# Scalars of the centring in SBUF, new orders ahead of the products, a held second cast, and a tail by column halves

### What does this kernel compute?

```
h = maximum(layernorm(x), 0)                    # x is 2048 x 256
h1 = h @ W_sa                                   # 256 x 256
scores = (h1 @ a_left)[:, None] + (h1 @ a_right)[None, :]
e = where(adj != 0, exp(-leaky_relu(scores, 0.01)), 0)      # adj is 2048 x 2048, of 0 and 1
x_a = (e / (sum(e, axis=1) + 1e-5)) @ h1
x_b = adj @ (h @ W_gcnb) + b_gcnb
attn_a = sigmoid(concat(adj @ h, h) @ Wa.T + ba)
attn_b = sigmoid(concat(adj @ h, h) @ Wb.T + bb)
out = x + sigmoid(attn_a * x_a + attn_b * x_b)
```

### Which lines change?

Twice the mean is stored with its sign turned, and the factor 2 that GpSimd multiplies by comes from SBUF, so the centring is a multiply and an add on every engine. ScalarE no longer turns the sign. The split of W_sa is shared by GpSimd and VectorE and comes after the second squares; some instructions of ScalarE and VectorE ahead of the products change places. GpSimd issues the second adjacency load once the first piece is turned, the third once the second is, and copies four tiles ahead in place of two. The reciprocal is taken of the product of both denominators. The last 256 rows are blended, squashed and finished in halves of 128 columns.

```diff
-    ARGUE, LEAK, SPLIT = 4, 3, 2
+    COPY, ARGUE, LEAK, SPLIT = 4, 4, 3, 2
...
+            nc.gpsimd.memset(two[:, :], 2.0).then_inc(two_ready, 1)
...
             def centre_tokens(*blocks):
                 g = blocks[0] // GROUP
+                pool.wait_ge(two_ready, 1)
                 pool.wait_ge(mean_ready, means_of(blocks[-1]) + 1)
...
-                    last = nc.gpsimd.tensor_scalar(xn[:, g % 2, b % GROUP, :], x_sb[:, b, :], 2.0, twice_mean[:, b:b + 1],
-                                                   ALU.mult, ALU.subtract)
+                    last = nc.gpsimd.tensor_scalar(xn[:, g % 2, b % GROUP, :], x_sb[:, b, :], two[:, 0:1],
+                                                   neg_twice_mean[:, b:b + 1], ALU.mult, ALU.add)
...
-            def split_w_sa():
+            def split_w_sa(c):
                 pool.wait_ge(w_sa_hi_ready, 1)
-                for c in range(DC):
-                    nc.gpsimd.tensor_tensor(w_sa_lo[:, c, :], w_sa_sb[:, c, :], w_sa_hi[:, c, :].bitcast(f32),
-                                            ALU.subtract).then_inc(w_sa_lo_ready, 1)
+                nc.gpsimd.tensor_tensor(w_sa_lo[:, c, :], w_sa_sb[:, c, :], w_sa_hi[:, c, :].bitcast(f32),
+                                        ALU.subtract).then_inc(w_sa_lo_ready, 1)
...
             add_squares(0)
-            split_w_sa()
             add_squares(1)
+            split_w_sa(0)
             pool.wait_ge(x_loaded[2], 16)
             load_piece(0)
             split_w_cat(0, slice(0, D))
             split_w_cat(1, slice(D, CAT))
             centre_tokens(7)
             add_squares(2)
-            pool.wait_ge(x_loaded[-1], 16)
-            load_piece(1)
             centre_tokens(8, 9)
             centre_tokens(10, 11)
             add_squares(3)
-            load_piece(2)
+            wait_piece(pool, 0)
+            load_piece(1)
+            take_adj(0)
             add_squares(4)
-            for n in range(SPLIT):
-                take_adj(n)
+            take_adj(1)
             centre_tokens(12, 13)
             centre_tokens(14, 15)
+            take_adj(2)
+            take_adj(3)
+            wait_piece(pool, TILES_A_PIECE)
+            load_piece(2)
             for n in range(ALL):
                 s, t = divmod(n, TILES)
                 if n % TILES_A_PIECE == 1 and piece(n) + 3 < PIECES:
                     load_piece(piece(n) + 3)
-                if n + SPLIT < ALL:
-                    take_adj(n + SPLIT)
+                if n + COPY < ALL:
+                    take_adj(n + COPY)
...
-                nc.scalar.activation(neg_twice_mean[:, 0:len(blocks)], twice_mean[:, blocks[0]:blocks[-1] + 1], ACT.Copy,
-                                     scale=-1.0).then_inc(neg_mean_ready, 1)
-                act.wait_ge(neg_mean_ready, 1)
...
+            hidden_hi(0)
             act.wait_ge(w_sa_loaded, 16)
             nc.scalar.activation(w_sa_hi[:, :, :], w_sa_sb[:, :, :], ACT.Copy).then_inc(w_sa_hi_ready, 1)
-            hidden_hi(0)
+            standard_deviation(0)
             act.wait_ge(w_sa_turned, 1)
             nc.scalar.activation(w_saT[:, :, :], w_saT_out[:, :].rearrange("p (k d) -> p k d", k=DC),
                                  ACT.Copy).then_inc(w_saT_ready, 1)
-            standard_deviation(0)
             hidden_hi(1)
...
-                nc.vector.tensor_tensor(twice_mean[:, blocks], stats[:, blocks, 1], stats[:, blocks, 4],
-                                        ALU.add).then_inc(mean_ready, 1)
+                nc.vector.scalar_tensor_tensor(neg_twice_mean[:, blocks], stats[:, blocks, 1], -1.0, stats[:, blocks, 4],
+                                               ALU.mult, ALU.subtract).then_inc(mean_ready, 1)
...
             hidden_lo(0)
+            split_w_sa(1)
             inverse_deviation(0)
...
             inverse_deviation(1)
-            h_low(0)
+            measure(4)
             dve.wait_ge(v_done, 1)
...
-            measure(4, 5)
+            measure(5)
             mean(2)
-            h_low(1)
+            h_low(0)
             measure(6, 7)
             mean(3)
+            h_low(1)
             h_low(2)
...
-                    nc.vector.tensor_scalar(den[:, i:i + 1], att_acc[s % 2][i][:, D:D + 1], DEN_EPS, None,
-                                            ALU.add).then_inc(den_ready, 1)
...
+                    nc.vector.scalar_tensor_tensor(den[:, r:r + 1], att_acc[s % 2][r][:, D:D + 1], DEN_EPS,
+                                                   one_plus[:, r, 0:1], ALU.add, ALU.mult).then_inc(den_ready, 1)
...
-                nc.vector.reciprocal(inv_den[:, r], den[:, r]).then_inc(inv_den_ready, 1)
...
-                nc.vector.tensor_tensor(att_scale[:, r], gate[:, r, 0], inv_den[:, r], ALU.mult).then_inc(att_scale_ready, 1)
+                nc.vector.reciprocal(att_scale[:, r], den[:, r]).then_inc(att_scale_ready, 1)
...
+            def squash_last(r):
+                act.wait_ge(y_ready, LAST)
+                for c in range(DC):
+                    half = slice(c * P, (c + 1) * P)
+                    act.wait_ge(last_mixed_ready, DC * r + c + 1)
+                    nc.scalar.activation(sig[:, r, half], mixed[:, r, half], ACT.Tanh, scale=0.5).then_inc(last_tanh_ready, 1)
...
+            def blend_last(r):
...
+                for c in range(DC):
+                    half = slice(c * P, (c + 1) * P)
+                    nc.vector.scalar_tensor_tensor(mixed[:, r, half], att_acc[LAST % 2][r][:, half], att_scale[:, r:r + 1],
+                                                   conv_gated[:, r, half], ALU.mult, ALU.add).then_inc(last_mixed_ready, 1)
...
+            def finish_last(r):
+                for c in range(DC):
+                    half = slice(c * P, (c + 1) * P)
+                    dve.wait_ge(last_tanh_ready, DC * r + c + 1)
+                    last = nc.vector.scalar_tensor_tensor(y[:, LAST % 2, r, half], sig[:, r, half], 0.5,
+                                                          x_sb[:, JB - RB + r, half], ALU.mult, ALU.add)
+                last.then_inc(last_y_ready[r], 1)
```

More of the change, by code:

```diff
@@ L74, in graph_layer @@
         stats = sb("stats", [JB, 6])
-        twice_mean = sb("twice_mean", [JB])
+        neg_twice_mean = sb("neg_twice_mean", [JB])
+        two = sb("two", [1])
         mean_diff = sb("mean_diff", [JB])
         squares = sb("squares", [JB])
-        neg_twice_mean = sb("neg_mean", [GROUP])
         std = sb("std", [JB])
@@ L101, in graph_layer @@
         den = sb("den", [RB])
-        inv_den = sb("inv_den", [RB])
         att_scale = sb("att_scale", [RB])
@@ L142, in graph_layer @@
         ident_ready = sem("ident_ready")
+        two_ready = sem("two_ready")
         consts_ready = sem("consts_ready")
@@ L161, in graph_layer @@
         rstd_ready = sem("rstd_ready")
-        neg_mean_ready = sem("neg_mean_ready")
         xn_act_ready = sem("xn_act_ready")
@@ L191, in graph_layer @@
         gate_ready = sem("gate_ready")
-        inv_den_ready = sem("inv_den_ready")
         att_scale_ready = sem("att_scale_ready")
@@ L196, in graph_layer @@
         tanh_ready = sem("tanh_ready")
+        last_mixed_ready = sem("last_mixed_ready")
+        last_tanh_ready = sem("last_tanh_ready")
         sig_ready = sem("sig_ready")
@@ L424, in centre_tokens @@
                 act.wait_ge(mean_ready, means_of(blocks[-1]) + 1)
-                nc.scalar.activation(neg_twice_mean[:, 0:len(blocks)], twice_mean[:, blocks[0]:blocks[-1] + 1], ACT.Copy,
-                                     scale=-1.0).then_inc(neg_mean_ready, 1)
-                act.wait_ge(neg_mean_ready, 1)
-                for i, b in enumerate(blocks):
+                for b in blocks:
                     last = nc.scalar.activation(xn[:, b // GROUP % 2, b % GROUP, :], x_sb[:, b, :], ACT.Identity,
-                                                bias=neg_twice_mean[:, i:i + 1], scale=2.0)
+                                                bias=neg_twice_mean[:, b:b + 1], scale=2.0)
                 last.then_inc(xn_act_ready, 1)
@@ L568, in _ @@
             for r in BOTH:
-                squash(LAST, [r])
+                squash_last(r)
         @block.vector
@@ L593, in centre_tokens, with split_w_sa @@
                     last = nc.vector.tensor_scalar(xn[:, b // GROUP % 2, b % GROUP, :], x_sb[:, b, :], 2.0,
-                                                   twice_mean[:, b:b + 1], ALU.mult, ALU.subtract)
+                                                   neg_twice_mean[:, b:b + 1], ALU.mult, ALU.add)
                 last.then_inc(xn_dve_ready, 1)
+            def split_w_sa(c):
+                dve.wait_ge(w_sa_hi_ready, 1)
+                nc.vector.tensor_tensor(w_sa_lo[:, c, :], w_sa_sb[:, c, :], w_sa_hi[:, c, :].bitcast(f32),
+                                        ALU.subtract).then_inc(w_sa_lo_ready, 1)
             def hidden_lo(p):
@@ L662, in gates, with weigh @@
```

(33 more changed lines are left out.)

### Where does the old version spend its time?

How to read it: one execution, slowest core, us unless ns; L and a number is a source line. 1 busy time by engine, 2 the same in 40 slices (tenths; PEclk the granted TensorE clock), 3 DMA queues, 4 the chain that set the end, 5 groups by cost and what they waited for, 6 DMA issues and landing times.

```text
span 200.4 us, 4534 instructions
## 1 busy us (share of the span) xinstructions
PE 190.9 (95%) x1549; PEld 187.9 (94%) x1549; DVE 168.9 (84%) x318; ACT 155.9 (78%) x352; POOL 100.4 (50%) x141
## 2 busy tenths in 40 slices
PE   6979889999999999999999999999999999999991
PEld 6879869999998999999999999999999999999990
DVE  2798787996745989989998999899989998999662
ACT  2578499798769997699869986996899599799310
POOL 2666979911312209812972496069407820981500
PEclk9999999999999999999999999999999999999998
DMA  6996999893941953699379929963993562100011
GB/s 177 336 139 98 119 140 139 136 160 64 137 72 34 150 105 82 95 132 160 92 108 131 180 61 122 189 109 73 138 199 68 105 105 56 42 14 3 0 52 52
DMA packets 43486, 21.92 MB, mean 109 GB/s; under 512 B 34620, under 2 KB 39368, under 8 KB 43464
## 3 DMA queue, kind: packets, MB, share of 16 engines
q1 hardware_dynamic: 39088, 13.24, 34.9%
q0 software_dynamic: 4352, 8.39, 29.7%
q10 hardware_dynamic: 24, 0.01, 0.0%
HBM read 19.54 MB, written 2.10 MB: 108 GB/s over the span
## 4 chain that ended last, share of the span: by engine, by line
PE 75%; ACT 7%; POOL 5%; issue 5%; DVE 3%; DMA 2%; SPq 0%; ACTq 0%; DVEq 0%; POOLq 0%
PE bank L951 15%; PE bank L953 15%; PE bank L952 14%; PE bank L938 14%; PE bank L937 14%; PE bank L876 3%; POOL xn L324 3%; DMA w_sa_sb<-in_L_gnn_W_sa_dram 2%; ACT score L470 2%; ACT h_hi L447 1%; ACT g_hi L457 1%; DVE h_lo L610 1%; DVE e_lo L639 1%; ACT score L480 1%; POOL w_sa_lo L349 1%
## 5 line engine op out<-in xcount | busy, mean ns | idle before, releaser
L951 PE MATMUL bank<-h_hi,e_hi 128*128 128x258 f32 x256 | 72.8, 284 | 0.7 <-DVE e_lo L639 0.7
L953 PE MATMUL bank<-h_hi,e_lo 128*128 128x258 f32 x256 | 72.3, 282 | 0.0
L952 PE MATMUL bank<-h_lo,e_hi 128*128 128x256 f32 x256 | 71.9, 281 | 0.0
L470 ACT ACTIVATE score<-score,own 128x256 f32<-128x256 f32 x128 | 58.0, 502 | 17.3 <-DVE score L631 16.7
L639 DVE TENSOR_TENSOR e_lo<-score,e_hi 128x512 fp32r<-128x512 f32 x64 | 57.1, 894 | 13.5 <-ACT score L480 13.4
L361 POOL CAST adjT<-adj_turned 128x512 fp32r<-128x512 bf16 x64 | 51.7, 828 | 32.9 <-PE bank L953 31.7
L631 DVE SCALAR_TENSOR_TENSOR score<-adj_turned,left_all 128x512 f32<-128x512 bf16 x64 | 66.0, 1032 | 0.4 <-DMA adj_turned<-adj_cast 0.4
L937 PE MATMUL bank<-g_hi,adjT 128*128 128x258 f32 x256 | 64.2, 283 | 0.0
L938 PE MATMUL bank<-g_lo,adjT 128*128 128x258 f32 x256 | 64.2, 283 | 0.0
L951 PEld LDWEIGHTS bank<-h_hi,e_hi 128*128 128x128 f32 x256 | 48.3, 189 | 1.1 <-DVE e_lo L639 1.1
L952 PEld LDWEIGHTS bank<-h_lo,e_hi 128*128 128x128 f32 x256 | 48.5, 190 | 0.0
(11 more groups left out here) (76 smaller groups left out, 190.7 us busy)
## 6 DMA issues: line engine op xcount, KB each, us to landing
adj_cast<-in_adj_dram POOLq DMA_DIRECT2D x16, 512.0 KB, 6.4
out_dram<-y SPq DMA_DIRECT2D x7, 256.0 KB, 2.1
x_sb<-in_x_dram SPq DMA_DIRECT2D x3, 512.0 KB, 7.1
x_sb<-in_x_dram SPq DMA_DIRECT2D x2, 256.0 KB, 2.9
adj_turned<-adj_cast SPq DMA_TRANSPOSE x32, 4.5
w_sa_sb<-in_L_gnn_W_sa_dram SPq DMA_DIRECT2D x1, 256.0 KB, 4.5
w_cat<-in_L_gnn_W_gcnb_dram SPq DMA_DIRECT2D x1, 256.0 KB, 4.8
out_dram<-y SPq DMA_DIRECT2D x2, 128.0 KB, 1.7
```

The lines of the kernel that those rows point to most:

```text
L470: last = nc.scalar.activation(score[:, n % SCORE_RING, b, :], score[:, n % SCORE_RING, b, :], ACT.Prelu, bias=own[:, j, RIGHT:RIGHT + 1], ...
L951: nc.tensor.matmul(acc[:, 0:SUM], hi, h_hi[:, j, :], start=j == 0, stop=False)
L952: nc.tensor.matmul(acc[:, 0:D], hi, h_lo[:, j, :], start=False, stop=False)
L953: last = nc.tensor.matmul(acc[:, 0:SUM], lo, h_hi[:, j, :], start=False, stop=j == JB - 1)
```

### How fast was the old version?

| what | value |
|---|---|
| time, median of 3 runs | 201.34 us (201.11 to 201.73) |
| profiled execution | 202.18 us, its span 200.4 us |
| TensorE products | 190.9 us busy, 95%, 1549 instructions |
| VectorE | 168.9 us busy, 84% |
| ScalarE | 155.9 us busy, 78% |
| GpSimd | 100.4 us busy, 50% |
| granted TensorE clock, mean | 0.996 |
| adjacency loads | 16, 512 KB each, 6.4 us from issue to landing (median) |
| adjacency transposes | 32, 4.5 us from issue to landing (median) |
| split of W_sa on GpSimd, L349 | 7.02 to 8.44 us, both halves |
| argument of the fifth tile on VectorE, L631 | starts at 35.79 us |

### What was expected?

TensorE was taken as the limit from about 42 us on, so only start-phase gaps (1.4 + 0.8 = 2.2 us) and the tail (0.35 us) could give time: 201.34 - 2.55 = 198.8 us, range 197.2 to 200.6 us.

### Did it help?

The kernel now needs 1.3% less time.

The changed kernel takes 198.87 us (median of 6 runs, 198.26 to 199.70 us) against 201.31 us beside it. The ratio is 0.9867, 95% interval 0.9839 to 0.9896, so it is faster, by 1.3%. The profiled execution took 198.98 us with a span of 197.1 us, 3.3 us under the span before. That is more than the 2.44 us between the medians, since the profiled execution before took 202.18 us, 0.9 us over its median: differences between the two traces are somewhat too large.

The account below looks back on a forecast made before the run.

Parts of the forecast that it names:

- The form of the instruction, not the data, makes it slow: Start phase, GpSimd's four centrings in a row: 1.13 us each should fall to about 0.45 us, readying tokens 8 to 11 sooner.
- 1.4 us of TensorE's gaps come back: Start phase: TensorE's weight loads barely fill 22 to 23 and 25 to 26 us; 1.4 us of that was expected back.
- The split of the weights, halved and put behind the second squares: Start phase: GpSimd's 1.42 us split, halved and moved, frees the chain to the third turn of tokens, about 0.8 us.
- The tail gives 0.35 us: Tail: dropping the multiply that made the scale saves 0.26 us, overlapping halves 0.1 us net; sum 0.35 us.
- The held load: Adjacency loads: alone, the first piece is turned by about 22 us, the second near 34 us, before the fifth tile's argument.
- The rival that was feared, a second piece 3.7 us late: Adjacency loads: second piece again needs 17.5 us, comes at 39.5 us, kernel takes 202.5 us; slower overall got 0.07.

### Why the prediction came out at the time, and which of its steps missed

The prediction said 198.8 us, faster; measured were 198.87 us against 201.31 us. That the total fits so well is in part luck: two of its terms are wrong by about half a microsecond each, in opposite directions.

The main cause: GpSimd's centring multiplied and then subtracted, which took 1.13 us for 128 x 256 values; a multiply and an add take 0.55 us. With the subtract alone put back into the changed kernel (the mean then has the wrong sign; the work is the same) the time was 201.00 us beside 201.60 us of the kernel before. The change as a whole gained 2.44 us, that kernel 0.60 us, so 1.84 us hang on the operation. With the centring alone changed in the kernel before, 1.2 us were gained (200.24 against 201.44 us).

When TensorE starts each turn of tokens shows where. Each row is one profiled execution, in us from its start; the third turn takes blocks 4 to 7, the fourth 8 to 11, the fifth 12 to 15:

| kernel | third turn | fourth turn | fifth turn | last product |
|---|---|---|---|---|
| before | 14.84 | 22.98 | 38.01 | 195.90 |
| the whole change | 14.37 | 21.63 | 35.88 | 193.05 |
| before, centring alone changed | 14.09 | 21.36 | 36.42 | 193.57 |
| changed, loads at their old places, last squares ahead of the first copy | 13.74 | 21.00 | 36.05 | 193.21 |
| changed, subtract put back | 14.75 | 23.26 | 38.29 | 195.46 |

- The form of the instruction, not the data, makes it slow, about 0.45 us each: right in mechanism, a little low in size (0.55 us). It is the operation, not where the factor is read: with the factor 2 as a constant and the add, one took 0.47 us and the kernel 198.90 us.
- 1.4 us of TensorE's gaps come back for it: this term was too small, as the add is worth 1.84 us in time. The row of four centrings before the fourth turn gives 0.88 us of that in the traces: from the third to the fourth turn it is 8.14 us before and 7.26 to 7.27 us in the three kernels above with the add. The 1.37 us of gaps that closed between 20 and 30 us match the forecast, but are not the work of this row alone; with the centring alone changed only 0.55 us closed there, as VectorE waited 1.57 us for the first piece of the adjacency and TensorE then 1.35 us for VectorE. The sum left out the centrings on either side. The one of block 7, which ended at 14.63 us before, 0.21 us ahead of the third turn, is 0.6 us shorter; and the second row of four had taken 5.87 us. Behind that row GpSimd made four copies together, VectorE's argument of the fifth tile lasted 3.12 us beside them, against 0.68 us for the same work undisturbed, and TensorE waited. From the fifth turn to the last product it is 157.89 us before and 157.15 to 157.17 us in the other four, so the shorter centring removes that wait by itself; but so do the other parts of the change with the subtract put back.
- The split of the weights, halved and put behind the second squares, frees about 0.8 us for the third turn of tokens: this step failed. The third turn came 0.47 us earlier, and not by the orders: with the centring alone changed it came 0.75 us earlier, and with all orders in place and the subtract put back 0.09 us. GpSimd's centring of block 7 began at 13.47 us before, at 13.19 us after, and at 13.28 us with the subtract put back. The squares were early, but VectorE then waited 0.61 us for TensorE's small products ahead of a copy, and the next mean took 1.02 us.
- The tail gives 0.35 us: right. The stretch from denominator to finish fell from 2.10 to 1.73 us; with whole columns and the joined reciprocal it was 1.85 us, so the reciprocal gave 0.25 us and the halves 0.12 us. That is read from traces; the times of that kernel (198.56 to 201.59 us, median 199.82 us) scatter too much to show it, and why its median is 0.95 us over the changed kernel is open.
- The held load brings the first piece to about 22 us, and the second near 34 us: right. The first was turned by 21.8 us and the second at 32.7 us, with no wait of VectorE. But the prediction gave the hold no term of its own, and it is worth nothing measurable: with both loads at their old places, and the last squares moved ahead of the first copy, the kernel took 199.00 us.
- The rival that was feared, a second piece 3.7 us late, did not come. The danger lay next to it, in a place that the prediction did not look at: the change puts GpSimd's first copy, which waits for the first piece, ahead of the squares of the last four blocks. With the loads at their old places and that order kept, the piece came at 25.2 us, the standard deviation ran at 27.9 us in place of 24.7 us, and TensorE issued no weight load from 28 to 30 us and seven in the 2 us after. Its granted clock then read 0.50, the lower of its two levels (1.2 of 2.4 GHz), from 32 to 35 us, and the kernel took 203.61 us. The Trainium skill, "TensorE: Matmul & The Clock Gate", What's actually happening, names these two rates and ties the lower one to an idle engine; the trace agrees (0 loads at 28 to 30 us, 0.50 from 32 us on).

What stays open: the change gained 1.2 us more than its centring alone. The tail explains 0.37 us. The rest, 0.9 us, is not taken apart. The traces show a place for it: from the fourth to the fifth turn it is 14.25 us in the changed kernel and 15.03 to 15.06 us in the other four, so these 0.78 us show only with the add, the orders and the early first piece together (with the factor as a constant it is 14.77 us). But the kernel without the hold, which lacks them, took about the same time; its third turn came 0.63 us earlier in its trace, and whether that is chance is not shown. With the subtract put back, the orders, the hold and the four tiles ahead gained 0.6 us together with the tail's 0.37 us.

### What carries over to other kernels?

Read the mean duration of one instruction against another of the same engine and size: a centring of 256 columns took 1.13 us where a multiply and add over 512 took 0.62 us, and that difference was worth more (1.84 us) than all else in the change (0.60 us). Storing the mean with its sign turned took VectorE no longer (0.16 us either way for two blocks) and lets every engine add. Follow such a saving through every place where the instruction stands, not only to the first wait; here it acted ahead of the third and of the fourth turn and behind the fifth. In a hand-written order never put work that others need behind a wait for a DMA: with the first piece turned at 24.4 to 25.2 us, the squares of the last blocks cost 4.6 us behind the first copy (203.61 us) against ahead of it (199.00 us), part of it by TensorE's clock.

### What did the runs show of the hardware?

- GpSimd, tensor_scalar, 128 x 256 fp32, the mean as an SBUF scalar, in the first row of four: multiply and subtract 1.13 us with the factor as a constant and 1.21 us with the factor from SBUF; multiply and add 0.47 us and 0.55 us. In the second row, beside more work of VectorE, each took longer (1.47 us in place of 1.13 us before).
- An argument of VectorE (bf16 and fp32 inputs, both in SBUF) took 0.68 us alone and up to 3.12 us beside a row of GpSimd copies. Here the kernel before copies three tiles in a row in the main phase:

```profile
100.36 1.73 POOL L361 CAST adjT<-adj_turned 128x512 fp32r<-128x512 bf16 x3
```

```profile
100.07 2.57 DVE L631 SCALAR_TENSOR_TENSOR score<-adj_turned,left_all 128x512 f32<-128x512 bf16 x1
```

  In both cases the argument ended 0.55 us after the last of the copies. The changed kernel copies four tiles ahead, in the same stretch one at a time, and the mean argument falls from 1032 to 829 ns:

```profile
L631 DVE SCALAR_TENSOR_TENSOR score<-adj_turned,left_all 128x512 f32<-128x512 bf16 x64 | 66.0, 1032 | 0.4 <-DMA adj_turned<-adj_cast 0.4
```

```profile
L644 DVE SCALAR_TENSOR_TENSOR score<-adj_turned,left_all 128x512 f32<-128x512 bf16 x64 | 53.0, 829 | 0.0
```

  It goes with the four tiles ahead and the orders around them, not with the centring: with the centring alone changed the mean is 1003 ns, and it is 810 to 834 ns in every other kernel that copies four ahead. That is 13 us less of VectorE's busy time, for most of which the end does not wait. The Trainium skill, "SBUF — State Buffer", SBUF: two separate sides, says that a VectorE instruction with two SBUF inputs and a GpSimd instruction that reads SBUF exclude each other for their whole length; the 2.57 us beside 1.73 us of copies agree with it, as does the end of the argument after the last copy.
- With the loads at their old places and the last squares behind the first copy, TensorE issued no weight load for 2 us and seven in the next 2 us; its granted clock then read 0.50 from 32 to 35 us, and was back at 1.00 from 36 us. From 32 to 36 us 25 weight loads were issued where a full stretch has about 40; at 0.12 us each I estimate 1.8 us for it.
